# Routing two graphs at a time, ahead of its use, in a graph layer with experts

### What is the reference?

```python
h = relu(layernorm(x))                       # per node
scores = h.mean(axis=1) @ router_w + router_b  # 4 scores per graph
top1 = argmax(scores, axis=-1)               # one expert per graph
out = adj @ (h @ expert_w[top1])             # per graph
# mean and variance of out over all graphs of an expert and all nodes
s, ss, cnt = segment sums of out, out*out, nodes by top1
y = (out - mean[top1]) * rsqrt(var[top1] + eps) * gamma[top1] + beta[top1]
x = x + relu(y)
```

### What was edited?

Routing is done for two graphs at a time, M0 for graphs 0 and 1 and M1 for graphs 2 and 3, and top1 lies on two partitions, one graph of a pair on each. mean_h is laid out so that one matmul takes the column of two graphs: 4 matmuls for a pair, in place of 16 for four graphs. The VectorE chain of M has five instructions (one compares and multiplies) on 2 partitions by 4 elements, where it had six on 1 partition by 16. The orders are rewritten: P and Z alternate on TensorE, M0 stands between P2 of the group before and Z2, M1 behind P0 of its group, and J behind P3. The count per expert is summed over the two partitions by the matmul with ones in the statistics.

```diff
-    PE_ORDER = "Z0 Z1 J P0 P1 Z2 P2 Z3 P3 M"
-    ACT_ORDER = "A2' A3' Z0 P0 A0 A1 Z1 P1 Z2 P2 Z3 P3"
-    DVE_ORDER = "M' Y0 Y1 S3' N0 Z0 S0 Z1 S1 Y2 N1 Z2 S2 Y3 J Z3"
-    POOL_ORDER = "N0 P0 N1 P1 P2 P3"
-    SP_ORDER = "X1 P0 X0 P1 J P2 P3"
-    AHEAD = {"sp": {"X0": 2, "X1": 1, "J": 2, "P": -1}, "pe": {"J": 1, "P": -1}, "act": {"A": 1, "P": -1},
-             "dve": {"N": 1, "J": 1, "S": -1}, "pool": {"N": 1, "P": -1}}
-    START = {("act", -1): "A0 A1 U2", ("act", 0): "A2' A3' Z0 Z1 Z2 Z3 A0 A1 U3",
-             ("dve", -1): "N0 N1 J U2", ("dve", 0): "Y0 Y1 Z0 Z1 N0 Y2 Y3 Z2 J Z3",
-             ("dve", 1): "M' N1' Y0 Y1 U3 N0 Z0 S0 Z1 S1 Y2 N1 Z2 S2 Y3 J Z3"}
+    PE_ORDER = "P0 M1 Z0 P1 Z1 P2 M0 Z2 P3 J Z3"
+    ACT_ORDER = "P0 A2 Z0 P1 A3 Z1 P2 A0 Z2 P3 A1 Z3"
+    DVE_ORDER = "M1 Y0 Z0 S0 Y1 N0 Z1 S1 M0 Y2 Z2 S2 Y3 J Z3 S3 N1"
+    POOL_ORDER = "P0 P1 N0 P2 P3 N1"
+    SP_ORDER = "P0 P1 X1 P2 P3 X0 J"
+    AHEAD = {"sp": {"X0": 2, "X1": 1, "J": 2, "P": -1}, "pe": {"J": 1, "P": -1, "M1": -1},
+             "act": {"A0": 1, "A1": 1, "P": -1}, "dve": {"N": 1, "J": 1, "S": -1, "M1": -1}, "pool": {"N": 1, "P": -1}}
+    START = {("act", -1): "A0 A1 U2", ("act", 0): "A2 Z0 A3 Z1 U3 A0 Z2 A1 Z3",
+             ("dve", -1): "N0 N1 J U2", ("dve", 0): "Y0 Z0 Y1 N0 Z1 M0 Y2 Z2 U3 Y3 J Z3 N1"}
+
+    def expert_of(group, g):
+
+        return top1[g % 2:g % 2 + 1, bass.ds(2 * group + g // 2, 1)]
...
                     elif token == "M":
...
-                        nc.vector.tensor_tensor(best[:], score[:], score_max[:].unsqueeze(2).to_broadcast([1, G, E]),
-                                                ALU.is_ge).then_inc(router_step, 1)
-                        wait(dve, router_step, 4 * group + 3)
-                        nc.vector.tensor_tensor(candidate[:], best[:], expert_less_e[:].unsqueeze(1).to_broadcast([1, G, E]),
-                                                ALU.mult).then_inc(router_step, 1)
-                        wait(dve, router_step, 4 * group + 4)
+                        nc.vector.scalar_tensor_tensor(out=candidate[:], in0=score[:], scalar=score_max[:], in1=expert_less_e[:],
+                                                       op0=ALU.is_ge, op1=ALU.mult).then_inc(router_step, 1)
...
-                        nc.vector.tensor_scalar(top1[:, bass.ds(G * group, G)], first[:], float(E), float(E - 1), ALU.add,
+                        nc.vector.tensor_scalar(top1[:, bass.ds(r, 1)], first[:], float(E), float(E - 1), ALU.add,
                                                 ALU.min).then_inc(routed, 1)
...
                     elif token == "M":
-                        wait(pe, mean_ready, G * (group + 1))
-                        wait(pe, routed, group)
-                        for k in range(G):
-                            for c in range(KC):
-                                last = nc.tensor.matmul(router_ps[0:1, E * k:E * k + E], mean_h[:, k, c:c + 1], rw[:, c],
-                                                        start=(c == 0), stop=(c == KC - 1))
+                        wait(pe, mean_ready, G * group + 2 * g + 2)
+                        wait(pe, routed, 2 * group + g)
+                        for c in range(KC):
+                            last = nc.tensor.matmul(router_ps[0:2, 0:E], mean_h[:, c, 2 * g:2 * g + 2], rw[:, c],
+                                                    start=(c == 0), stop=(c == KC - 1))
                         last.then_inc(router_scored, 1)
                     elif token == "P":
...
-                        if g == 0:
-                            wait(pe, routed, group + 1)
-                        e = pe.value_load(top1[0:1, bass.ds(n, 1)], min_val=0, max_val=E - 1)
+                        if g % 2 == 0:
+                            wait(pe, routed, 2 * group + g // 2 + 1)
+                        e = pe.value_load(expert_of(group, g), min_val=0, max_val=E - 1)
```

More of the change, by code:

```diff
@@ L509, in expert_layer @@
     z_lo = sb("z_lo", [128, G, KC, N], F32R)
-    mean_h = sb("mean_h", [128, G, KC])
+    mean_h = sb("mean_h", [128, KC, G])
     sums = sb("sums", [N, 2, E, D])
     rw = sb("rw", [128, KC, E])
[L513 to L520, removed]
+    rb = sb("rb", [2, E])
+    expert_less_e = sb("expert_less_e", [2, E])
+    score = sb("score", [2, E])
+    score_max = sb("score_max", [2, 1])
+    candidate = sb("candidate", [2, E])
+    first = sb("first", [2, 1])
+    top1 = sb("top1", [2, B // 2], I32)
     bn = sb("bn2", [N, G, 6])
@@ L532, in expert_layer @@
     beta_sb = sb("beta_sb", [128, E, KC])
-    is_expert = sb("is_expert", [1, E, B])
-    count = sb("count", [1, E])
-    inv_count1 = sb("inv_count1", [1, E])
+    is_expert = sb("is_expert", [2, E, B // 2])
+    count = sb("count", [2, E])
+    all_count = sb("all_count", [128, E])
     inv_count = sb("inv_count", [128, E])
@@ L713, in body @@
                         n = G * group + g
-                        if g == 0:
-                            wait(pool, routed, group + 1)
-                        e = pool.value_load(top1[0:1, bass.ds(n, 1)], min_val=0, max_val=E - 1)
+                        if g % 2 == 0:
+                            wait(pool, routed, 2 * group + g // 2 + 1)
+                        e = pool.value_load(expert_of(group, g), min_val=0, max_val=E - 1)
                         wait(pool, out_copied, n + 1)
@@ L788, in count_rows @@
                 dve.wait_ge(counted, E)
-                then_wait(nc.vector.tensor_reduce(count[:], is_expert[:], X, ALU.add))
-                then_wait(nc.vector.tensor_scalar(count[:], count[:], float(N), 1.0, ALU.mult, ALU.max))
-                nc.vector.reciprocal(inv_count1[:], count[:]).then_inc(count_ready, 1)
+                nc.vector.tensor_reduce(count[:], is_expert[:], X, ALU.add).then_inc(count_ready, 1)
             def body(i, stays):
@@ L819, in body @@
                         if g == 0 and isinstance(group, int):
-                            dve.wait_ge(routed, group + 1)
-                        e = dve.value_load(top1[0:1, bass.ds(n, 1)], min_val=0, max_val=E - 1)
+                            dve.wait_ge(routed, 2 * group + 2)
+                        e = dve.value_load(expert_of(group, g), min_val=0, max_val=E - 1)
                         wait(dve, squared, n + 1)
@@ L831, in body @@
                         wait(dve, z_made, n + 1)
-                        wait(dve, router_scored, group)
+                        wait(dve, router_scored, 2 * (group - 1) + g // 2 + 1)
                         if g == 0:
-                            wait(dve, routed, group)
-                        nc.vector.tensor_copy(mean_h[:, g].rearrange("p (a b) -> p a b", a=2), z[:, :, :, N]).then_inc(mean_ready, 1)
+                            wait(dve, routed, 2 * group)
+                        nc.vector.tensor_copy(mean_h[:, :, g].rearrange("p (a b) -> p a b", a=2), z[:, :, :, N]).then_inc(mean_ready, 1)
                     elif token == "Z":
@@ L841, in body @@
                     elif token == "M":
-                        if isinstance(group, int) and group == 0:
+                        r = 2 * group + g
+                        if isinstance(r, int) and r == 0:
                             dve.wait_ge(consts, 2)
[L844 to L847, removed]
@@ L854, in body @@
-                        nc.vector.tensor_tensor(candidate[:], best[:], expert_less_e[:].unsqueeze(1).to_broadcast([1, G, E]),
-                                                ALU.mult).then_inc(router_step, 1)
-                        wait(dve, router_step, 4 * group + 4)
+                            dve.wait_ge(const_loaded, 80)
+                        wait(dve, router_scored, r + 1)
+                        nc.vector.tensor_tensor(score[:], router_ps[0:2, 0:E], rb[:], ALU.add).then_inc(router_step, 1)
@@ L857, in body @@
                         nc.vector.tensor_reduce(first[:], candidate[:], X, ALU.min).then_inc(first_ready, 1)
[L858 to L859 removed]
+                        wait(dve, first_ready, r + 1)
+                        nc.vector.tensor_scalar(top1[:, bass.ds(r, 1)], first[:], float(E), float(E - 1), ALU.add,
                                                 ALU.min).then_inc(routed, 1)
@@ L956, in _ @@
             pe.wait_ge(count_ready, 1)
-            nc.tensor.matmul(router_ps[:, 0:E], ones[0:1, :], inv_count1[:], start=True, stop=True).then_inc(inv_count_made, 1)
+            nc.tensor.matmul(router_ps[:, 0:E], ones[0:2, :], count[:], start=True, stop=True).then_inc(inv_count_made, 1)
             for n in range(2 * E):
```

22 lines of the change are left out of this document (12 added, 10 removed).

### What did one profiled run look like?

One profiled execution on the slowest core, in us unless ns is written; L12 is line 12 of the kernel. 1 busy time (PEld: TensorE's weight loads), 2 busy tenths in 40 slices (PEclk: granted clock), 3 DMA queues, 4 the chain that ended last, 5 costly groups with the idle time before them and its releaser, 6 DMA issues. The chain is left out here.

```text
span 1557.9 us, 39084 instructions
## 1 busy us (share of the span) xinstructions
PE 1480.9 (95%) x11474; PEld 1264.9 (81%) x11475; DVE 1137.4 (73%) x2641; ACT 999.9 (64%) x3145; POOL 444.7 (29%) x529
## 2 busy tenths in 40 slices
PE   7999999999999999999999999999969999998885
PEld 6888888888888888888888888888757777777775
DVE  4777777777777777777777777777676667676685
ACT  4667666766676677666666766676644454453495
POOL 0223222322223222222232222222223343443200
PEclk9999999999999999999999999999879999999997
DMA  5965556666655566665555666654524332220798
GB/s 180 254 145 142 125 125 144 150 151 152 144 131 125 128 148 147 155 148 145 126 125 135 148 150 151 149 139 112 136 89 135 123 124 87 67 68 14 268 406 327
DMA packets 142135, 230.37 MB, mean 148 GB/s; under 512 B 17666, under 2 KB 34050, under 8 KB 142082
## 3 DMA queue, kind: packets, MB, share of 16 engines
q1 hardware_dynamic: 133634, 212.95, 52.7%
q10 hardware_dynamic: 8448, 16.78, 2.8%
HBM read 89.15 MB, written 39.85 MB: 83 GB/s over the span
## 5 line engine op out<-in xcount | busy, mean ns | idle before, releaser
L268 POOL TENSOR_TENSOR prob<-prob,norm 128x512 f32<-128x512 f32 x256 | 266.3, 1040 | 789.3 <-DVE norm L372 789.3
L301 ACT ACTIVATE prob<-logits,neg_max 128x128 f32<-128x128 f32 x1024 | 398.1, 394 | 69.7 <-DVE neg_max L361 69.6
L43 PE MATMUL bank<-hT_hi,w_hi 128*128 128x256 f32 x1024 | 303.1, 296 | 2.5 <-DVE hT_lo L405 2.2
L43 PE MATMUL bank<-hT_lo,w_hi 128*128 128x256 f32 x1024 | 290.7, 284 | 0.0
L43 PE MATMUL bank<-hT_hi,w_lo 128*128 128x256 f32 x1024 | 290.6, 284 | 0.0
L356 DVE SCALAR_TENSOR_TENSOR logits<-scores_ps,adj 128x512 f32<-128x512 f32 x256 | 176.7, 690 | 134.1 <-PE scores_ps L420 133.6
L308 ACT ACTIVATE probT<-probT_ps 128x512 f32<-128x512 f32 x256 | 152.7, 596 | 143.2 <-PE probT_ps L427 143.2
L43 PEld LDWEIGHTS bank<-hT_hi,w_hi 128*128 128x128 f32 x1024 | 196.7, 192 | 21.2 <-issue 19.5
L43 PEld LDWEIGHTS bank<-hT_lo,w_hi 128*128 128x128 f32 x1024 | 197.3, 193 | 0.0
L43 PEld LDWEIGHTS bank<-hT_hi,w_lo 128*128 128x128 f32 x1024 | 196.9, 192 | 0.0
L301 ACT ACTIVATION_READ_ACCUMULATOR prob<-logits,neg_max 128x1 f32 x1024 | 195.7, 191 | 0.0
(11 more groups left out here) (138 smaller groups left out, 2921.5 us busy)
## 6 DMA issues: line engine op xcount, KB each, us to landing
stack<-qk SPq DMA_DIRECT2D x768, 128.0 KB, 2.5
x_in<-in_x SPq DMA_DIRECT2D x32, 512.0 KB, 4.7
x_res<-in_x SPq DMA_DIRECT2D x64, 256.0 KB, 2.9
x_dram<-x_res SPq DMA_DIRECT2D x64, 256.0 KB, 3.0
x_in<-x_dram SPq DMA_DIRECT2D x32, 512.0 KB, 3.7
y<-outs ACTq DMA_DIRECT2D x16, 1024.0 KB, 11.8
w_hi<-x_dram SPq DMA_DIRECT2D x8, 1024.0 KB, 17.9
out_dram<-outs SPq DMA_DIRECT2D x24, 256.0 KB, 2.0
```

Of the source, the lines that this page charges most:

```text
L43: last = nc.tensor.matmul(out, a, b, start=(n == 0), stop=(n == len(terms) - 1))
L268: nc.gpsimd.tensor_tensor(prob[:, slot], prob[:, slot], norm[:, slot].unsqueeze(2).to_broadcast([N, R, N]), ALU.mult).then_inc(normed, 1)
L301: last = nc.scalar.activation(prob[:, slot, r], logits[:, slot, r], ACT.Exp, bias=neg_max[:, slot, r:r + 1], accum_out=row_sum[:, slot, r: ...
```

### What were the times without the change?

| what | us |
| --- | --- |
| median of 3 runs (lowest, highest) | 1561.91 (1559.69, 1562.31) |
| the profiled execution | 1559.98 |
| its span | 1557.9 |
| busy: TensorE, VectorE, ScalarE, GpSimd | 1480.9, 1137.4, 999.9, 444.7 |
| mean granted TensorE clock, as a share of full speed | 0.977 |

### What happened to the run time?

Run time went down by 1.3%.

| | before | after |
| --- | --- | --- |
| median, us (lowest to highest) | 1561.11 (1559.69 to 1562.31, 4 runs) | 1541.11 (1539.17 to 1543.26, 4 runs) |
| profiled execution, us | 1559.98 | 1542.55 |
| its span, us | 1557.9 | 1540.4 |

The ratio is 0.9873, with a 95% interval of 0.9854 to 0.9891: 20 us faster, where 14 had been forecast (1547, range 1529 to 1560). The profiled executions are 17.4 apart.

The account below looks back on a forecast made before the run. TensorE bounded the kernel before, with a wait at P0; VectorE would bound the new one at 17.2 us a group. -8.3 - 2 - 1.5 - 0.7 + 0.3 = -12.2 from 1559.98: 1547.8, stated as 1547, range 1529 to 1560.

Parts of the forecast that it names:

- TensorE's group, 16.2: Steady group on TensorE: products, aggregations and two halves of M at about 0.45 each, 16.2 us (15.8 if no restart shows).
- VectorE without GpSimd, 14.4: VectorE's steps in a steady group, 13.1, plus two waits for z_hi of 0.65 each: 14.4 us.
- VectorE held up by GpSimd, 2.8: Steady group: each of four GpSimd adds blocks VectorE once for about 0.7, 2.8 us, making VectorE's group 17.2.
- Top of one element: VectorE's write of top1: with one element it may escape GpSimd's hold-up of 0.86, 1.7 at most for two; left open.
- Steady stage, -8.3 and -2: Fourteen groups: 0.6 us saved in each, -8.3, and three early groups at 16.5 in place of 17.2, -2.
- Signs: What the trace would show: among others S mostly at 1.37 and VectorE's busy time a group from 12.3 to about 15.
- Start, -1.5: First group: P0 at about 1164.8, 3.8 us earlier, with Z0, Z1 and J (2.4) still to do: -1.5 (-4 to +1).
- End, -0.7: Last four products: 13.1 us in place of 13.80, including a wait of 1.5 at P2 for M1: -0.7.
- Statistics, +0.3: Statistics: two short VectorE instructions move behind the matmul with ones, on the path: +0.3 us.
- Rival 1: Steady groups: TensorE stays the bound at 16.2 us, hold-ups under 1.8 a group; 1536 (1530 at 15.8); chance 0.28.
- Rival 2: Steady groups: the wait only moves, M1's routing holds P2, VectorE's group 17.8; 1558 to 1561; chance 0.10.
- rival 3: Steady groups: slower, four blocks of 1.05 by adds make VectorE's group 18.6; 1569; chance 0.12.

Follow-up runs that it names:

- e4_small_adds: The change, with GpSimd adding only 8 of the 512 columns of each product to the sums; 1532.01 us, ratio 0.9806.
- e9_top_of_two: The change, with top writing two elements a partition in place of one; 1549.29 us, ratio 0.9924.
- e6_swap: The change, with S2 and Z2 exchanged in VectorE's order, so that S2 follows Y2; 1530.97 us, ratio 0.9799.
- e1_top_in_four: The kernel before, with top written by four instructions of one element in place of one of four; 1554.71 us, ratio 0.9950.

### Why was the prediction right?

The forecast was that VectorE becomes the bound at 17.2 us a group and that the wait moves to P2, behind M1. This is what the trace shows, with 17.04 and a wait of 0.67 (16.95 over the fourteen groups), and what e4_small_adds, e9_top_of_two and e6_swap confirm: VectorE's time taken away is gained until TensorE's 16.13, time added is lost. The mechanism was right; that the size of the group came so near was luck, since two of its terms were off by 1.7 and more in opposite directions. By its steps:

- **TensorE's group, 16.2.** Right: 16.13 where it runs without a gap, with 0.47 for a half of M where 0.45 was set.
- **P0's wait gone.** Right.
- **VectorE without GpSimd, 14.4.** 1.7 too low. The group of 17.03, from Y0 at 1326.14 to Y0 at 1343.17, less the hold-up of 0.95, is 16.1. N1 to M1 took 2.53 and not 2.07, with 0.38 of issue at the loop's turn; Y0 to Z0 1.04 and not 0.72, since ScalarE made A2 before z_hi; the other steps were up to 0.2 longer each, 0.9 together, which is more than either of these two.
- **VectorE held up by GpSimd, 2.8.** Two to three times too high: 0.95 in the group shown, one S of four, and 1.3 on average over the fourteen groups (18.6 us, by 16 S and 3 comparing steps). The argument that an add always begins before its S holds only where VectorE is in time; being late it mostly found its own add over, which the prediction had named but not priced, and the one S that was held met the next product's add and paid 0.95, not 0.68. In the group shown the errors of 1.7 and 1.85 cancelled.
- **Top of one element.** Left open, with its price of 0.86. It isn't held up. The page "VectorE: DVE Perf Modes" of the Trainium skill, section "Mode 2×_2P", asks for an outermost dimension, of more than one element, that is even (or odd and equal on both sides); the runs show that two and four elements meet GpSimd and one doesn't, so one doesn't count as odd and equal.
- **The comparing step** was held up in 4 of 32.
- **Steady stage, -8.3 and -2.** -11.8. One early group was faster (16.38, from 1182.62 to 1199.00), not three at 16.5, and nearly all the rest took 16.8 to 17.3.
- **Signs.** Two of those named did not come: S was longer than alone in 21 of 64 and not mostly, and VectorE's busy time in a group rose from 12.3 to 12.9, not to about 15.
- **Start, -1.5.** This is the step that failed most: -5.0 (3.3 ahead of P0, 1.7 in group 0). P0 of group 0 was forecast at 1164.8 and came at 1164.69, with U3 as its releaser, though 0.6 of that is an attention layer that ended earlier. But 2.4 us were then charged for Z0, Z1 and J as still to do; they are part of every group's 16.1 and had been paid there. Of the 1.7 of group 0, 0.8 is what every group gains.
- **End, -0.7.** -0.5, with the wait of P2 that was foreseen (1.07 in the list, forecast 1.5).
- **Statistics, +0.3.** None: from the last product to GpSimd's power step it is 9.65 in both.

Rival 1, TensorE the bound, was one exchange of tokens away: that is what e6_swap is. Its estimate of 1536 for this is 5 above the 1531 measured, mainly for the same reason at the start. Rival 2 had the right mechanism and too little gain, rival 3 was wrong: a late VectorE met one or two adds a group, not four.

### What carries over to other kernels?

When a wait is moved ahead, lay out the in-order work of the engine that serves it: its sum over a period, with every round trip to another engine and every register read, decides where the wait comes back. Put between an instruction and the answer it waits for something that has a latency of its own, as the read of an index. And a fast engine's tiny instruction can be held for a microsecond by a big one on GpSimd: look at its length in the trace beside the same instruction when GpSimd is idle, and change its form before its place.

### What had not been expected of the hardware

- The same scalar instruction writing top took 0.13 to 0.14 us with one element a partition, whether an add of GpSimd ran or not (11 of 32 began beside one in the change, 56 of 64 in e1_top_in_four). With two or four elements it took 0.16 alone, and 0.88 to 1.12 in each of the 25 that began beside an add. One element more cost 8 us of the kernel, 6.2 of them in the loop.
- The change did not make VectorE meet GpSimd less. In the fourteen groups VectorE's instructions were lengthened by 18.6 us in both kernels: before, 11.1 in top, 4.7 in S and 2.8 in the best step; after, 15.4 in S and 3.2 in the comparing step. Short adds gave 15.8 us in the loop of the kernel before and 13.3 in that of the change, so only a small part of the 17.3 can be put down to cheaper hold-ups.
